# One-hot lookups for two blocks at once in an embedding-and-interaction kernel, with layer 1 moved and two drains added

### What does this kernel compute?

```python
e = jnp.stack([tbl_0[ids[:, 0]], ..., tbl_25[ids[:, 25]]], axis=1)   # 2048 x 26 x 128
T = jnp.concatenate([dense[:, None, :], e], axis=1)                  # 27 vectors per sample
Z = jnp.einsum('bnd,bmd->bnm', T, T)
z = Z[:, iu0, iu1]                                                   # 351 pairs
h = jnp.concatenate([z, r_dense], axis=1)                            # 479 inputs
h = jnp.maximum(h @ W_top1 + b_top1, 0.0)                            # 512
h = jnp.maximum(h @ W_top2 + b_top2, 0.0)                            # 256
y = h @ W_top3
```

### What was edited?

Except for block 0, for the last block's rest and for four fields of block 1, a lookup now serves two neighbouring blocks: its one-hot matrix has 512 columns, 256 of each block, so the table's weights are loaded once for both (`JOBS`). Of the nine fields, four are looked up in an even block for it and the next one, and five in an odd block for the next one and itself; odd blocks' vectors lie five columns further on in `fieldsT` (`base`), so that fields of two blocks can lie there at once. Block 1's four other fields are looked up at 256 columns inside block 0, between its grams. Layer 1 of the block before moves from ahead of tile 1's first transposes to behind the second gram group of tile 0 and the transposes that follow it. On VectorE a drain is added behind the copy of the dense vector, and one between the second and third of the four comparisons of a half of the third unit; units of a single field of 256 columns are now made in the layout of the first two (three rows, an odd number of columns). Two halves more are made ahead at the end of a block, and two of the four weight splits move from block 0 to block 1.

```diff
+
+
+BLOCKS, TABLES, ODD_TABLES, SHIFT = 8, 9, 5, 5
+
+
+def block_jobs(n):
+
+    first, second = range(ODD_TABLES), range(ODD_TABLES, TABLES)
+    if n == 0:
+        return [(t, (0,)) for t in range(TABLES)]
+    if n == BLOCKS - 1:
+        return [(t, (n,)) for t in first]
+    if n % 2 == 0:
+        return [(t, (n, n + 1)) for t in second]
+    return [(t, (n,)) for t in second if n == 1] + [(t, (n + 1, n)) for t in first]
+
+
+def block_units(jobs):
+
+    units = []
+    for f, (_, of) in enumerate(jobs):
+        if units and len(of) == 1 and len(units[-1]) == 1 and len(jobs[units[-1][0]][1]) == 1:
+            units[-1].append(f)
+        else:
+            units.append([f])
+    return units
+
+
+JOBS = [block_jobs(n) for n in range(BLOCKS)]
+JOB_UNITS = [block_units(jobs) for jobs in JOBS]
+
+
+def base(n):
+    return SHIFT * (n % 2)
+
+
+def column(t):
+
+    return t if t < ODD_TABLES else 27 - TABLES + t
 
...
+def unit_size(n, j):
+
+    return sum(len(JOBS[n][f][1]) for f in JOB_UNITS[n][j])
+
+
 def apart(n, j):
 
-    return n > 0 and j < APART_UNITS
+    return n > 0 and (j < APART_UNITS or unit_size(n, j) < UNIT)
 
 
...
     TURNS = [[TB * sum(TG[:n]) + h * TG[n] for h in range(TB)] for n in range(NB)]
-    LOOKUPS = [sum(ONEHOTS[:n]) for n in range(NB + 1)]
-
-    UNITS = [-(-o // UNIT) for o in ONEHOTS]
+    LOOKUPS = [sum(len(JOBS[m]) for m in range(n)) for n in range(NB + 1)]
+    UNITS = [len(JOB_UNITS[n]) for n in range(NB)]
     UNITS_BEFORE = [sum(UNITS[:n]) for n in range(NB + 1)]
-    LAST_OF_UNIT = [(n, min(UNIT * (u + 1), ONEHOTS[n]) - 1) for n in range(NB) for u in range(UNITS[n])]
-    EARLY, EARLY_AT, LAYER3_AT = 2, NG - 2, NH + 1
-    EARLY_ONEHOTS = [0] + [2] * (NB - 1)
+    LAST_OF_UNIT = [(n, fs[-1]) for n in range(NB) for fs in JOB_UNITS[n]]
+    EARLY, EARLY_AT, LAYER3_AT, LAYER1_AT = 2, NG - 2, NH + 1, 1
+
+    EARLY_ONEHOTS = [0, TABLES - ODD_TABLES] + [2] * (NB - 2)
 
 
...
@@ -381,15 +423,18 @@
             def onehots(n, f):
                 use = ("onehot", n, f)
                 wait_bank(use)
-                if n == 0 or f >= ONEHOTS[n - 1]:
-                    eng.wait_ge(lo_made, f + 1)
+                table, of = JOBS[n][f]
+                if n == 0:
+                    eng.wait_ge(lo_made, table + 1)
+                j = [f in fs for fs in JOB_UNITS[n]].index(True)
+                u, size = UNITS_BEFORE[n] + j, len(of) * BS
+                at = (f - JOB_UNITS[n][j][0]) * BS
                 for half in range(2):
-                    u = UNITS_BEFORE[n] + f // UNIT
                     eng.wait_ge(onehot_ready, 2 * u + half + 1)
                     for c in range(HC):
                         for part in (table_hi, table_lo):
-                            mm = eng.matmul(bank(use)[:, 0:BS], part[:, f, half * HC + c, :],
-                                            onehot[:, u % RING, half * HC + c, f % UNIT * BS:(f % UNIT + 1) * BS],
+                            mm = eng.matmul(bank(use)[:, 0:size], part[:, table, half * HC + c, :],
+                                            onehot[:, u % RING, half * HC + c, at:at + size],
                                             start=(half == 0 and c == 0 and part is table_hi),
...
-                    eng.wait_ge(bank_out, NUMBER["onehot", n, ONEHOTS[n] - 1] + 1)
+                    eng.wait_ge(bank_out, NUMBER["onehot", n, len(JOBS[n]) - 1] + 1)
                     eng.wait_ge(dense_in_fields, n + 1)
+                elif n == 0:
+                    eng.wait_ge(bank_out, NUMBER["onehot", 1, EARLY_ONEHOTS[1] - 1] + 1)
 
             def layer1_products(n, c, tiles, first, last):
...
@@ -473,24 +520,41 @@
                         onehots(0, f)
                         if f in FIRST_TURNS:
                             transposes(0, 0, FIRST_TURNS[f])
+                elif n == 1:
+                    for g in range(TG[1]):
+                        onehots(1, EARLY_ONEHOTS[1] + g)
+                        transposes(1, 0, g)
                 else:
-                    for k in range(max(TG[n] - EARLY, ONEHOTS[n])):
-                        if EARLY_ONEHOTS[n] <= k < ONEHOTS[n]:
+                    for k in range(max(TG[n] - EARLY, len(JOBS[n]))):
+                        if EARLY_ONEHOTS[n] <= k < len(JOBS[n]):
                             onehots(n, k)
                         if k + EARLY < TG[n]:
                             transposes(n, 0, k + EARLY)
-                if n == 1:
-                    eng.wait_ge(weights_loaded, 16 * N_WEIGHTS)
-                    eng.wait_ge(lo_made, NU)
-                if n > 0:
-                    layer1(n - 1)
                 transposes(n, 1, 0)
                 tile_in_fields(n, 0)
-                for m in range(max(NH, TG[n] - 1)):
-                    if m < NH:
-                        grams(n, [m])
-                    if m < TG[n] - 1:
-                        transposes(n, 1, 1 + m)
+                if n == 0:
+                    grams(0, [0])
+                    transposes(0, 1, 1)
+                    grams(0, [1])
+                    onehots(1, 0)
+                    grams(0, [2])
+                    onehots(1, 1)
+                    grams(0, [3])
+                    for f in (2, 3):
+                        transposes(0, 1, f)
+                        onehots(1, f)
+                    transposes(0, 1, 4)
+                else:
+                    for m in range(max(NH, TG[n] - 1)):
+                        if m < NH:
+                            grams(n, [m])
+                        if m < TG[n] - 1:
+                            transposes(n, 1, 1 + m)
+                        if m == LAYER1_AT:
+                            if n == 1:
+                                eng.wait_ge(weights_loaded, 16 * N_WEIGHTS)
+                                eng.wait_ge(lo_made, NU)
+                            layer1(n - 1)
                 if 0 < n < NB - 1:
                     layer2(n - 1)
...
+                table, of = JOBS[n][f]
                 eng.wait_ge(bank_made, k + 1)
-                if f == 0 and n > 0:
+                if n == 1 and f == 0:
+                    eng.wait_ge(gram_made, NH)
+                elif f == (EARLY_ONEHOTS[1] if n == 1 else 0) and n > 0:
                     eng.wait_ge(gram_made, NG * n)
-                eng.activation(fieldsT[:, :, :, NI - f].rearrange("p (h g) q -> p h q g", g=GR),
-                               layer_ps[k % 2][:, 0:BS].rearrange("p (h q g) -> p h q g", q=QUADS, g=GR),
-                               ACT.Copy).then_inc(bank_out, 1)
+                if len(of) == 1:
+                    eng.activation(fieldsT[:, :, :, base(n) + column(table)].rearrange("p b q -> p (b q)"),
+                                   layer_ps[k % 2][:, 0:BS], ACT.Copy).then_inc(bank_out, 1)
+                else:
+                    eng.activation(fieldsT[:, :, :, column(table):column(table) + SHIFT + 1:SHIFT]
+                                   .rearrange("p b q f -> p f (b q)"),
+                                   layer_ps[k % 2][:, 0:2 * BS].rearrange("p (f s) -> p f s", s=BS),
+                                   ACT.Copy).then_inc(bank_out, 1)
 
...
+                                eng.wait_ge(weights_loaded, 16 * N_WEIGHTS)
+                            for c in range(C1):
+                                layer1_out(n - 1, c)
                 if 0 < n < NB - 1:
                     layer2_out(n - 1)
                     layer3_out(n - 1)
...
@@ -667,6 +758,8 @@
                     mm.then_inc(onehot_ready, 1)
                 else:
                     for c in range(half * HC, (half + 1) * HC):
+                        if n > 0 and j == APART_UNITS and c % HC == HC // 2:
+                            eng.drain()
                         eng.tensor_scalar(onehot[:, u % RING, c, 0:size], ids_all[:, j * PAIR:j * PAIR + size],
                                           row_number[:, c:c + 1], None, ALU.is_equal)
                     eng.drain().then_inc(onehot_ready, 1)
@@ -683,9 +776,11 @@
                 eng.wait_ge(dense_loaded, 16 * (n + 1))
                 if n > 0:
                     eng.wait_ge(gram_made, NG * n)
-                eng.tensor_copy(fieldsT[:, :, :, 0].rearrange("p (h g) q -> p h q g", g=GR),
+                eng.tensor_copy(fieldsT[:, :, :, base(n) + ODD_TABLES].rearrange("p (h g) q -> p h q g", g=GR),
                                 denseT[:, :].rearrange("p (h q g) -> p h q g", q=QUADS, g=GR))\
                    .then_inc(dense_in_fields, 1)
+                if n > 0:
+                    eng.drain()
 
             def dense_parts(n):
...
@@ -748,9 +843,21 @@
                     for g in range(UNITS[0] - 1, TG[0]):
                         fields_out(0, 0, g)
                     dense_field(0)
+                elif n == 1:
+                    dense_field(1)
+                    for g in range(TG[1]):
+                        for i in range(2):
+                            if ahead < 2 * UNITS[1]:
```

(160 more changed lines are left out.)

### Where does the old version spend its time?

One profiled execution on the slowest core, in us unless ns is written; L12 is line 12 of the kernel. 1 busy time (PEld: TensorE's weight loads), 2 busy tenths in 40 slices (PEclk: granted clock), 3 DMA queues, 4 the chain that ended last, 5 costly groups with the idle time before them and its releaser, 6 DMA issues.

```text
span 397.3 us, 7852 instructions
## 1 busy us (share of the span) xinstructions
PE 367.8 (93%) x2976; PEld 353.8 (89%) x2976; DVE 234.7 (59%) x502; ACT 178.3 (45%) x388; POOL 283.7 (71%) x287
## 2 busy tenths in 40 slices
PE   0867897899999999999999999999999999999976
PEld 0867687899999999999999999999999999999965
DVE  4999932786348671878348671868348671832420
ACT  3551434544364363644364363544364363644432
POOL 6787777877777777877777777877777777873320
PEclk9998969999999999999999999999999999999989
DMA  7876223252224423252224323252224323221110
GB/s 264 317 256 226 60 60 103 65 183 54 72 69 115 139 59 83 56 193 55 72 60 123 133 58 83 57 192 54 72 61 125 131 59 82 56 58 35 22 20 1
DMA packets 22530, 39.55 MB, mean 100 GB/s; under 512 B 6954, under 2 KB 14415, under 8 KB 22494
## 3 DMA queue, kind: packets, MB, share of 16 engines
q0 software_dynamic: 9184, 18.00, 17.2%
q1 hardware_dynamic: 13170, 21.00, 16.1%
q10 hardware_dynamic: 140, 0.07, 0.1%
HBM read 35.94 MB, written 0.01 MB: 90 GB/s over the span
## 4 chain that ended last, share of the span: by engine, by line
PE 67%; POOL 15%; issue 7%; ACT 5%; DMA 4%; SPq 1%; DVE 0%; ACTq 0%; POOLq 0%
PE layer L391 26%; PE gram_ps L405 21%; POOL rows L356 15%; PE layer L456 5%; PE turned L378 4%; PE layer L422 3%; PE layer L424 3%; PE layer L423 3%; DMA h<-in_tables 2%; ACT fieldsT L532 2%; ACT gram L562 1%; DMA pairs<-rows 1%; ACT fieldsT L525 1%; PE layer L464 1%; DMA rows<-in_table,gather_ids 1%
## 5 line engine op out<-in xcount | busy, mean ns | idle before, releaser
L356 POOL DMA_INDIRECT rows<-in_table,gather_ids x272 | 277.1, 1019 | 84.1 <-issue 81.7
L391 PE MATMUL layer<-onehot,table_hi 128*128 128x256 f32 x576 | 142.1, 288 | 17.3 <-DVE table_lo L728 9.8
L391 PE MATMUL layer<-onehot,table_lo 128*128 128x256 f32 x576 | 139.8, 284 | 0.0
L391 PEld LDWEIGHTS layer<-onehot,table_hi 128*128 128x128 f32 x576 | 110.4, 192 | 20.2 <-issue 17.8
L405 PE MATMUL gram_ps<-fieldsT 128*122 128x104 f32 x1024 | 120.7, 273 | 1.3 <-issue 1.2
L405 PEld LDWEIGHTS gram_ps<-fieldsT 128*122 128x122 f32 x1024 | 116.7, 191 | 5.3 <-issue 4.4
L391 PEld LDWEIGHTS layer<-onehot,table_lo 128*128 128x128 f32 x576 | 110.5, 192 | 0.0
L562 ACT ACTIVATE gram<-gram_ps 26x208 f32<-26x208 f32 x180 | 60.7, 337 | 62.2 <-PE gram_ps L405 37.9
L670 DVE TENSOR_SCALAR onehot<-ids_all,row_number 128x512 fp32r<-128x512 int32 (+1 forms) x208 | 79.9, 445 | 9.7 <-issue 5.7
L664 DVE TENSOR_SCALAR onehot<-ids_all,row_number 128x513 fp32r<-128x513 int32 x112 | 74.9, 734 | 10.4 <-DMA ids_all<-in_ids_t 10.4
L532 ACT ACTIVATE fieldsT<-layer 128x256 f32<-128x256 f32 x72 | 45.4, 636 | 65.9 <-PE layer L391 58.4
(11 more groups left out here) (67 smaller groups left out, 204.9 us busy)
## 6 DMA issues: line engine op xcount, KB each, us to landing
ids_all<-in_ids_t SPq DMA_DIRECT2D x8, 778.5 KB
rows<-in_table,gather_ids POOLq DMA_INDIRECT x272, 2.7
ids_all<-in_ids_t SPq DMA_DIRECT2D x8, 519.0 KB
gram<-in_tables SPq DMA_DIRECT2D x7, 512.0 KB, 5.5
h<-in_tables SPq DMA_DIRECT2D x2, 512.0 KB, 7.4
denseT<-in_dense SPq DMA_DIRECT2D x8, 128.0 KB
h<-in_w SPq DMA_DIRECT2D x4, 256.0 KB, 3.5
pairs<-gram SPq DMA_DIRECT2D x15, 39.0 KB
```

Of the source, the lines that this page charges most:

```text
L356: eng.indirect_dma_start(rows[:, h, f, :], None, gather_tables[f], bass.IndirectOffsetOnAxis(ap=gather_ids[:, n * TB + h, f:f + 1], axis=0))\
L391: mm = eng.matmul(bank(use)[:, 0:BS], part[:, f, half * HC + c, :], onehot[:, u % RING, half * HC + c, f % UNIT * BS:(f % UNIT + 1) * BS], ...
```

### How fast was the old version?

| | |
|---|---|
| time, median of 3 (lowest to highest) | 398.68 us (398.30 to 398.93) |
| profiled execution: its time, its span | 399.12 us, 397.3 us |
| TensorE matmuls busy | 367.8 us (93%) |
| GpSimd busy | 283.7 us (71%) |
| VectorE busy | 234.7 us (59%) |
| ScalarE busy | 178.3 us (45%) |
| one block in the steady part (119.1 to 163.8 us) | 44.7 us |
| in it, TensorE matmuls busy, GpSimd busy | 44.68 us, 34.34 us |
| mean granted clock of TensorE, of 1 | 0.983 |

### What happened to the run time?

The edit cost 10.5% of the run time.

The changed kernel takes 439.79 us (median; 439.67 to 444.46) where the kernel before, timed beside it, takes 398.81 us: 1.105 times as long, with a 95% interval of 1.101 to 1.109. It was forecast at 389.3 us and is 41 us slower.

The account below looks back on a forecast made before the run. GpSimd and TensorE were taken as full from about 30 us, with GpSimd not waiting for TensorE. TensorE's 3.1 us lag plus 6.3 us from gathers made 9.4 us, 398.7 to 389.3 us, range 383.5 to 394.5.

Parts of the forecast that it names:

- TensorE would be some 19 us shorter: TensorE from block 2 on: lookup matmuls fall from 104.5 us to 85.7 us, some 19 us less.
- A wide lookup matmul was put at 0.216 us: TensorE lookups: a 512-column matmul takes about 0.216 us, at most 0.242, against 0.121 us for 256 columns.
- the lookups moved out of block 1: TensorE in block 0: the moved lookups of block 1 fill idle time there; no separate size given.
- The end can come forward only by what TensorE lags and what gathers gain.: End of kernel: GpSimd does not wait for TensorE, so only TensorE's 3.1 us lag plus the gathers' gain can be saved.
- Gathers give back 0.9 us a block.: GpSimd gathers: drains break VectorE stretches that hold one gather per block; 0.9 us per block, 6.3 us over seven.
- The strongest way to a slower time: held gathers, 404.7 us.: GpSimd: VectorE's comparisons hold one more gather per block by 1.3 us, 9.1 us against 3.1; chance of slower 0.05.

### Why was the prediction wrong?

**The main cause.** The kernel lost 41 us because TensorE has to wait, in each of blocks 1 to 6, for VectorE to copy the gathered fields of the second tile, which VectorE does only after it has subtracted the pairs and made two slow halves of the next block's one-hot matrix (in blocks 2, 4 and 6 these also wait for the next block's ids). Before the change TensorE had seven lookups and layer 1, some 19 us, between the end of one block's grams and that point, and waited for nothing; after it 7.5 or 11.2 us of lookups are left in blocks 2 to 6, and layer 1 stands behind the copy. The waits come to 28.1 us in all, and behind a wait of 6.05 us the transposes and the first quarter of layer 1 run at the lower clock (1.11 us for four transposes instead of 0.44, 0.21 us instead of 0.12 for a matmul). With these two halves put behind the copies and nothing else altered, the kernel takes 405.96 us instead of 439.79: 34 of the 41 us are in that order. From these transposes to the next gram group behind layer 1, the six blocks take 49.1 us in the changed kernel and 36.9 in the reordered one; these 12 us and the 28.1 us of waits make 40, about the loss, and the 34 are what is left of them after small waits that the reordered kernel has elsewhere.

**"TensorE would be some 19 us shorter."** Wrong in size, in two ways, though the sum of the forecast did not use it. A wide lookup matmul was put at 0.216 us from layer 2's, with 0.242 as the most; it takes 0.2325, where two narrow ones take 0.237 to 0.242, so the width saves 2 to 4% of a lookup and not 11%. Layer 2's matmuls were no measure: they have 256 columns, of plain float32, while the lookups' operands are rounded (float32r), and a matmul of 256 columns takes 0.118 to 0.121 us with these and 0.216 with those. The Trainium skill, TensorE: Matmul & The Clock Gate, section "Back-to-back issue gap", gives about 216 ns for 512 columns as the isolated gap at the full clock, and 131 ns as the sustained one; this trace has 232.5 for back-to-back lookups, longer than both, and the measurement decides.

And the lookups moved out of block 1 were to fill idle time in block 0, so that the five that block 1 now does in advance for block 2 came free. TensorE reaches the lookups made ahead for block 2 at 117.1 us instead of 108.6, 8.5 us later, of which 3.28 us are block 1's wait; in the reordered kernel, without that wait, it reaches them at 116.1 us. Five narrow lookups are worth some 9.5 us, so they cost most of what they save. Over the whole kernel no lookup is saved: 1152 narrow matmuls became 432 wide and 288 narrow ones, and by the prices above the width is worth 2 to 4 us in all.

**"The end can come forward only by what TensorE lags and what gathers gain."** This is the step that failed. It took for granted that nothing new could hold TensorE. The sum had a row for each piece of work that got shorter or moved, and none for what the moved piece had been hiding. The trace of the kernel before showed it: in one window of 5.70 us TensorE was in layer 1 throughout while VectorE made eight comparisons, 5.33 us, and the copy of the fields came behind them with 0.70 us to spare. Layer 1's move was in the forecast's diff and in no term of its sum. In the kernel before, that move alone costs 9.2 us (408.02 us); in the changed kernel, undoing it alone gives 11 us back (429.02 us). Even in the reordered kernel the premise does not hold: TensorE, which then waits for no gather, sets the time, and 405.96 us is still 17 us above the forecast.

**Why undoing the move is not enough.** The lookups had been a cover too. With layer 1 back ahead of the copies, it waits 3.9 us for the pairs in a block with two wide lookups behind the grams, because their moves, rounding and subtraction end 12.9 us after the grams and only 7.8 us of lookups are left there. Two wide lookups made ahead are 7.5 us, where two narrow ones were 3.8. With only one made ahead the kernel takes 420.20 us, 8.8 us less; a wait of 2.65 us remains in each of five blocks, whether three or four lookups stand there: ScalarE now rounds the pairs behind the copy of the last lookup, and the copy, the rounding and the subtraction make up the wait. That this order is the cause was read from the traces and not tried.

**"Gathers give back 0.9 us a block."** The direction was right, the size about half: in the kernel before, six gathers between 70 and 340 us take 2.25 to 2.33 us, and after the change one, at 68.6 us, takes 2.46, and none behind it over 1.4. With layer 1 alone moved all six stayed long (2.33 to 2.52 us), so the move did not shorten them; the drains were not run alone. In the reordered kernel, where GpSimd hardly waits for TensorE, the last gather is issued by 359.3 us instead of 362.6, 3.3 us earlier and not 6.3. But it changed nothing, since there the last field is turned at 374.8 us instead of 368.2; and in the changed kernel GpSimd waits 19.6 us for TensorE's transposes, and its last gather is out 33 us before the last field is turned. The Trainium skill, SBUF — State Buffer, section "A bandwidth-pool intuition that's wrong (but worth ruling out)", says that GpSimd's descriptor writing, beside a VectorE copy, is blocked until that instruction's end and some 115 ns more; the trace of the kernel before agrees in the last step, with four back-to-back comparisons ending at 252.26 us and the long gather at 252.38, though here it was held through four instructions and not one.

**"The strongest way to a slower time: held gathers, 404.7 us."** Not what happened: the gathers became shorter (1006 ns on the mean instead of 1019). The stronger way was a wait on TensorE itself, of which the forecast did not think.

**What stays open.** With the two halves behind the copies, 7 us are still missing against the kernel before. Two kinds of small waits have grown there: ahead of gram groups 5.3 us in all instead of 1.2 (0.83 us ahead of the first grams in blocks 2 to 6, where by the timeline ScalarE's copy of the last lookup ends just before; layer 1 used to stand between the two), and ahead of layer 3 4.6 us instead of 1.7 (0.40 to 0.75 us in blocks 1 to 6). That is 7.0 us more, as much as is missing, but they were not tested one by one, and what ScalarE's rounding of the pairs costs in its new place was not tried.

### What carries over to other kernels?

Before a piece of work is moved or shortened on the engine that is always busy, look at what the other engines do during it: whatever they finish just in time behind it is hidden by it, and becomes a wait once the cover is gone. On an engine that works in order, put what the next stage waits for ahead of work that is only for the next block; here that order alone was worth 34 us. A wait of some microseconds on TensorE can also cost the lower clock behind it, so it may be counted at more than its length: here it did behind each of the six waits of 3.15 to 6.36 us in the changed kernel, and behind two of five waits of 2.65 us in the kernel with layer 1 put back and one lookup made ahead.

### What the hardware did that was not expected

Behind a wait of 6.05 us on TensorE the granted clock was 0.52 over the next 3.6 us, the lower level of 1.2 GHz, and then 1.00 again; layer 1's matmuls took 0.21 and then 0.12 us each. Doubling a lookup matmul from 256 to 512 columns took it from 0.118 to 0.121 us to 0.2325 us: with the weight load beside it, the narrow one already ran at nearly the same rate per column. And a matmul of 256 columns of plain float32 (layer 2) took 0.216 us, where one of rounded float32r operands (layer 1) took 0.12.
